# Four small factors moved from VectorE to ScalarE, and a new order of the products in two split sums

**Profiler page.** One profiled execution on the slowest core, in us unless ns is written; L12 is line 12 of the kernel. 1 busy time (PEld: TensorE's weight loads), 2 busy tenths in 40 slices (PEclk: granted clock), 3 DMA queues, 4 the chain that ended last, 5 costly groups with the idle time before them and its releaser, 6 DMA issues. The chain is left out here.

```text
span 2821.8 us, 56096 instructions
## 1 busy us (share of the span) xinstructions
PE 2744.6 (97%) x21448; PEld 1896.0 (67%) x21448; DVE 2084.5 (74%) x3362; ACT 1496.3 (53%) x2098; POOL 1820.5 (65%) x1534
## 2 busy tenths in 40 slices
PE   7999989999999999999999999999999999979999
PEld 6776646666676766676766667676667676655665
DVE  6899967777777777777777777777777777778552
ACT  4777755555555555555555555555555555532221
POOL 3344346777677777677777767777767777745553
PEclk9999999999999999999999999999999999989999
DMA  6555565564555555455556455555645454554331
GB/s 229 197 195 188 182 206 159 145 188 131 183 172 151 171 154 180 142 178 146 171 144 187 131 184 171 154 169 150 185 142 173 146 175 139 165 134 132 99 95 51
DMA packets 573858, 451.03 MB, mean 160 GB/s; under 512 B 25174, under 2 KB 516822, under 8 KB 573598
## 3 DMA queue, kind: packets, MB, share of 16 engines
q1 hardware_dynamic: 571278, 438.78, 50.9%
q0 software_dynamic: 2320, 8.76, 0.9%
HBM read 378.25 MB, written 69.21 MB: 159 GB/s over the span
## 5 line engine op out<-in xcount | busy, mean ns | idle before, releaser
L1567 PE MATMUL p_l<-vt_split,sig 128*128 128x512 f16 x5376 | 1214.1, 379 | 5.3 <-PEq L312 5.3
L1567 PEld LDWEIGHTS p_l<-vt_split,sig 128*128 128x128 f16 x5376 | 517.5, 98 | 567.6 <-issue 8.5
L1176 POOL TENSOR_TENSOR sig<-z,sig 128x512 f16<-128x512 f32 x381 | 544.6, 1451 | 505.4 <-ACT sig L1445 500.5
L1589 PE MATMUL p_d<-y_split,p_split 128*128 128x192 f16 x9216 | 796.3, 247 | 9.7 <-DVE p_split L1272 9.7
L1589 PEld LDWEIGHTS p_d<-y_split,p_split 128*128 128x128 f16 x9216 | 767.4, 98 | 27.1 <-DVE p_split L1272 10.6
L1268 DVE SCALAR_TENSOR_TENSOR p_k<-cheb_tile,fac,p_c 128x1024 f32<-128x1024 f32 x384 | 478.9, 1275 | 309.4 <-PE p_c L1576 306.8
L1272 DVE TENSOR_TENSOR p_split<-p_k,p_split 128x1024 f16<-128x1024 f32 x384 | 591.3, 1540 | 3.4 <-ACT p_split L1455 3.4
L1455 ACT ACTIVATE p_split<-p_k 128x1024 f16<-128x1024 f32 x384 | 404.3, 1053 | 263.9 <-DVE p_k L1268 255.3
L1433 ACT ACTIVATE z<-z 128x1024 f32<-128x1024 f32 x126 | 132.3, 1050 | 335.1 <-DVE z L1259 335.1
L1445 ACT ACTIVATE sig<-z 128x512 f16<-128x512 f32 x381 | 218.0, 619 | 87.3 <-POOL z L1187 81.8
L884 PE MATMUL p_y<-kx,xt 96*128 96x288 f16 x1536 | 205.2, 287 | 20.7 <-DVE kx L583 13.4
(11 more groups left out here) (257 smaller groups left out, 3393.4 us busy)
## 6 DMA issues: line engine op xcount, KB each, us to landing
cheb_tile<-in_cheb SPq DMA_DIRECT2D x384, 512.0 KB, 4.9
share<-in_bs SPq DMA_DIRECT2D x128, 512.0 KB, 3.5
y_scratch<-yt SPq DMA_DIRECT2D x128, 288.0 KB, 2.3
y_split<-y_scratch SPq DMA_DIRECT2D x128, 288.0 KB, 5.2
xf<-in_x SPq DMA_DIRECT2D x16, 768.0 KB, 6.9
cheb_rows<-in_cheb SPq DMA_DIRECT2D x24, 512.0 KB, 4.9
x_res<-in_x SPq DMA_DIRECT2D x128, 96.0 KB, 2.1
x_scratch<-hold SPq DMA_DIRECT2D x128, 96.0 KB, 1.7
```

Of the source, the lines that this page charges most:

```text
L1176: nc.gpsimd.tensor_tensor(sig[:, par, f, 1], src, sig[:, par, f, 0], ALU.subtract).then_inc(s_lo, 1)
L1567: last = nc.tensor.matmul(p_l[:, bank], sig[:, par, f, w, t * P:(t + 1) * P], vt[:, v, x, t], start=(start and t == 0 and w == 0 and x == ...
L1589: last = nc.tensor.matmul(p_d[:, j % 2, 0:C], pkx[:, w, k, t], yx[:, bp, t, m, k * C:(k + 1) * C], start=(t == 0 and k == 0 and w == 0 and ...
```

**Starting point.**

| what | value |
|---|---|
| median of 3 runs | 2824.52 us |
| profiled execution | 2823.59 us, span 2821.8 us |
| mean granted TensorE clock | 0.993 |
| busy, share of the span: PE, DVE, ACT, POOL | 97%, 74%, 53%, 65% |
| first stage, 200 to 300 us: PE, DVE, ACT, POOL busy | 92.22, 93.89, 78.28, 42.01 us |

**Computes.**

```python
# x: (16, 1024, 12, 16) float32; per batch b, with x normalised over its 1024 channels
E = softmax(Ve @ sigmoid(prod_t + be), axis=1)              # 12 x 12 per batch
x_tat = einsum('bnft,btu->bnfu', xp, E)
lhs_s = einsum('bnft,t->bnf', x_tat, W1) @ W2
rhs_s = einsum('f,bnft->btn', W3, x_tat)
prod_s = einsum('bnt,btm->bnm', lhs_s, rhs_s)
S = softmax(Vs @ sigmoid(prod_s + bs), axis=1)              # 1024 x 1024 per batch
rhs_c = einsum('kij,bij,bift->kbjft', cheb, S, x_tat)
out = relu(einsum('kbjft,kfo->bjot', rhs_c, Theta))
# then a residual, and a feed-forward part with a gate over ten experts
```

**Patch.** ScalarE instead of VectorE makes the four parts of `klf`, between its copies of `y(6)` and `y(7)`. On TensorE the six products of a sum come in another order: in `lr_product` those with the high part of `kl` first, then a wait for its low part; in `y` those with the high part of `kx` first, the wait for its low part behind them. The set of products is the same.

```diff
@@ -553,19 +553,9 @@
                         def factors(p, pp, meanwhile):
 
                             dve.wait_ge(s["erep"], p + 1)
+                            wait(dve, s["klf"], 4 * p)
                             nc.vector.tensor_copy(er[:, :, :], p_e[0:HC, 64:96].rearrange("p (h u) -> p h u", h=2)).then_inc(s["er"], 1)
                             dve.wait_ge(s["er"], p + 1)
-                            wait(dve, s["klh"], p)
-                            wait(dve, s["kll"], p)
-
-                            for h in range(2):
-                                nc.vector.scalar_tensor_tensor(klf[:, h, 0:48], w2r[:, :], 1.0, er[:, h, 12:13].broadcast_to([HC, 48]),
-                                                               ALU.mult, ALU.mult).then_inc(s["klf"], 1)
-                                nc.vector.scalar_tensor_tensor(klf[:, h, 64:112].rearrange("p (g u) -> p g u", g=4),
-                                                               er[:, h, 0:12].unsqueeze(1).broadcast_to([HC, 4, T]), 1.0,
-                                                               w3r[:, 0:1].unsqueeze(2).broadcast_to([HC, 4, T]),
-                                                               ALU.mult, ALU.mult).then_inc(s["klf"], 1)
-
                             wait(dve, s["kh"], 2 * p)
                             wait(dve, s["kl"], 2 * p)
                             def base_factor(h):
@@ -753,6 +743,15 @@
                             nc.scalar.activation(xr[:, h, 512 * q:512 * q + 512], p_t[0:HC, q, :],
                                                  ACT.Copy).then_inc(s["cp"], 1)
 
+                        def kl_factors(p):
+                            act.wait_ge(s["er"], p + 1)
+                            wait(act, s["kll"], p)
+                            for h in range(2):
+                                nc.scalar.activation(klf[:, h, 0:48], w2r[:, :], ACT.Copy, scale=er[:, h, 12:13]).then_inc(s["klf"], 1)
+                                nc.scalar.activation(klf[:, h, 64:112].rearrange("p (g u) -> p g u", g=4),
+                                                     er[:, h, 0:12].unsqueeze(1).broadcast_to([HC, 4, T]), ACT.Copy,
+                                                     scale=w3r[:, 0:1]).then_inc(s["klf"], 1)
+
                         def kl_high(p, pp):
                             act.wait_ge(s["klf"], 4 * p + 4)
                             nc.scalar.activation(kl[:, pp, 0], klf[:, :, :], ACT.Copy, scale=K_UP).then_inc(s["klh"], 1)
@@ -853,6 +852,7 @@
                                                  scale=erc[:, 0:1]).then_inc(s["etr"], 1)
                             lr_high(p, 1)
                             y_high(p, 6)
+                            kl_factors(i)
                             y_high(p, 7)
 
                         act.wait_ge(s_rootc, 4)
@@ -863,28 +863,30 @@
                     def _(pe):
                         def lr_product(p, pp, h):
 
-                            n = 0
+                            for m in range(2):
+                                for half in range(2):
+                                    nc.tensor.matmul(p_t[:, h, :], kl[:, pp, 0, half, :], xt[:, pp, m, half, 512 * h:512 * h + 512],
+                                                     start=(m == 0 and half == 0), stop=False)
+                            if h == 0:
+                                pe.wait_ge(s["kll"], p + 1)
                             for half in range(2):
-                                for w, m in ((0, 0), (0, 1), (1, 0)):
-                                    last = nc.tensor.matmul(p_t[:, h, :], kl[:, pp, w, half, :], xt[:, pp, m, half, 512 * h:512 * h + 512],
-                                                            start=(n == 0), stop=(n == 5))
-                                    n += 1
+                                last = nc.tensor.matmul(p_t[:, h, :], kl[:, pp, 1, half, :], xt[:, pp, 0, half, 512 * h:512 * h + 512],
+                                                        start=False, stop=(half == 1))
                             last.then_inc(s["lr"], 1)
 
                         def y(p, pp, t):
                             if p is None:
                                 return
                             wait(pe, s["yl"], 8 * p + t - 1)
-                            n = 0
-                            for half in range(2):
-                                if t == 0:
-                                    pe.wait_ge(s["kl"], 2 * p + half + 1)
-                                for w, m in ((0, 0), (0, 1), (1, 0)):
+
+                            for m, w in ((0, 0), (0, 1), (1, 0)):
+                                for half in range(2):
+                                    if t == 0 and w == 0:
+                                        pe.wait_ge(s["kl" if m else "kh"], 2 * p + half + 1)
                                     for c in range(2):
                                         last = nc.tensor.matmul(p_y[:, t % 2, c, 0:KC // 2], xt[:, pp, w, half, t * P:(t + 1) * P],
                                                                 kx[:, pp, m, half, c * (KC // 2):(c + 1) * (KC // 2)],
-                                                                start=(n == 0), stop=(n == 5))
-                                    n += 1
+                                                                start=(m == 0 and w == 0 and half == 0), stop=(m == 1 and half == 1))
                             last.then_inc(s["y"], 1)
 
                         def transposes(i, par, r):
@@ -960,7 +962,7 @@
                                 if i is None:
                                     pe.wait_ge(s["qt"], 2 * B)
                                     score(0, 0)
-                                pe.wait_ge(s["kll"], p + 1)
+                                pe.wait_ge(s["klh"], p + 1)
                                 pe.wait_ge(s["xtl"], 2 * p + 2)
                                 if i is not None:
                                     pe.wait_ge(s["cp"], 4 * i + 3)
```

**After the run.** The edit hardly moved the run time (+0.19%).

The changed kernel took 2831.37 us (median of 13 executions, 2822.87 to 2840.38). The kernel before, run again beside it on the same chips, took 2827.36 us (13 executions, 2824.05 to 2830.55). The ratio is 1.0019, with a 95% interval of 1.0011 to 1.0027: about 0.2% slower.

A forecast was written before the change was run, and what follows sets the result against it. The first stage was taken as bound by a loop across engines through the Newton chain, not TensorE: 0 to 0.2 us over 15 steps plus about 1 us in the last, some 2 us, gives 2822.5 us; range 2812 to 2828 us.

The forecast's parts named there:

- The forecast of no more than 0.2% either way: Whole kernel: a time within 0.2% of the kernel before, chance 0.61; faster had 0.27, slower 0.12.
- most of the gain turns into a longer wait at y(2): First stage, TensorE: of the 13.4 us waited for kx's low part, most reappears at y(2), waiting for `y_low(0)`.
- the 0.3 us that the prediction gave to y(2) before: First stage, kernel before: y(2) was said to wait 0.3 us a step already for `y_low(0)`.
- A gain of 0 to 0.2 us a step: First stage: shorter loop from moving four factors to ScalarE, 0 to 0.2 us a step over 15 steps.
- The 1 us forecast for the last step: Last step of the first stage: a gain of about 1 us, as no copies stand in the way.
- The factors push the copies and with them the transposes back by 0.8 us: Steps with late `er`: 0.8 us lost, 7 times, for 2830 us; strongest way to slower (slower: chance 0.12).
- kl's high part starts within 0.2 us of its old 258.84: First of two steps shown, ScalarE: kl's high part starts at most 0.2 us from its old time.
- the estimate of 0.6 to 0.8: ScalarE: its four small factor instructions take 0.6 to 0.8 us together.

**Why the prediction was wrong.**

- **The forecast of no more than 0.2% either way held narrowly; the range of 2812 to 2828 us did not.** The time was 2831.37 us, 3.4 us above it. Part of that is the chips: the kernel before, at 2824.52 us when the prediction was made, took 2827.36 us beside the changed one. The ratio of 1.0019 on 2824.52 us would be 2829.9 us, still above the range.
- **Main cause of the loss: TensorE's clock, which falls to half in the first stage of some executions.** In the profiled execution a fall of some 14 us, right behind the waits at y(2) and y(3), made one step 28.0 us long instead of 21.9. Another profiled execution of the same kernel, without a fall, had a span of 2819.9 us against 2828.9; the kernel before had 2821.8. Of the executions that were not profiled only the mean clock is known: over 13 the time goes from 2822.87 us at 0.995 to 2840.38 us at 0.986, and 6 of them were low (a mean granted clock of 0.990 or less), against 2 of 83 executions of the kernel before in the later comparisons. Filling just the waits of y(2) and y(3) with products that nobody reads, which adds work, brought 2823.66 us, a ratio of 0.9996 (0.9987 to 1.0005) to the kernel before, with none of 11 executions low. Filling the new wait in front of the transposes instead, on the same chip, left 6 of 11 low and a ratio of 1.0017 (1.0001 to 1.0032).
- **The step that failed: "most of the gain turns into a longer wait at y(2)", priced at nothing.** As a statement on waits it held: the wait for kx's low part fell from 13.4 to 2.7 us, that for `y_low` rose from 5.1 to 11.9 us (45 to 390 us). At full clock that costs nothing. But the new wait of y(2), 0.41 or 0.75 us, stands right in front of the old 0.31 us of y(3), and there the clock can fall: in both profiles with falls (the changed kernel as it is, and with only the transposes' wait filled), four falls in all, the first slow products are those of y(3) in a step in which y(2) had waited 0.75 us. The sum had no term for the clock. One row was also misread: the 0.3 us that the prediction gave to y(2) before were the wait of y(3). Y(2) had no wait, but no room either, so that its conclusion stood.
- **"A gain of 0 to 0.2 us a step" from moving the factors, some 2 us in all: at full clock the size was right, but by luck.** Eleven steps of the first stage, from the second to the thirteenth writing of `er`, took 244.6 us instead of 246.1, 0.14 us a step, and in the profile without a fall the second stage began at 392.1 us instead of 394.8. But the gain is not the factors': with the new order alone the eleven steps take 243.1 us (243.5 in another profile), with the factors alone 247.5 us. By these the order, credited with nothing, saves about 3 us, and the factors, credited with the gain, cost about 1.4. The 1 us forecast for the last step cannot be told apart: from the sixteenth `er` to the second stage it is 27.4 us before, 28.2 and 26.8 in the two profiles of the changed kernel.
- **"The factors push the copies and with them the transposes back by 0.8 us", the way to slower: the wait is there (0.81 us in the step read, 5.0 us in 7 waits) but does not bring the low clock.** That is what filling it showed: as said above, 6 of 11 executions were still low.
- **"kl's high part starts within 0.2 us of its old 258.84", since on ScalarE the factors stand ahead of the copies: right, counted from `er`.** It came 2.61 us behind `er`, before 2.54, and 2.79 in both in the next step. The four factors took 0.9 us on ScalarE, a little over the estimate of 0.6 to 0.8. VectorE was rid of the four factors, but its next instruction, `kf`, took 2.47 us there instead of about 0.75: whichever came first behind `er` was held while GpSimd's subtraction ran (to 252.71 + 3.41 = 256.12 us).

That the new order in `y` is needed for the low clock is shown as far as counts go: with y's old order and everything else changed, and with the factors alone, 0 of 22 executions were low; with the whole change 9 of 24. The count misses a single fall, as in the profiled execution at 0.992, so that 0 low does not mean no fall. Whether the order suffices stays open. Alone it was low in 2 of 23 executions, one at 2846.26 us, although its wait in front of y(2) is the same 0.75 us; why the factors beside it make the fall more frequent was not found. What the factors alone cost (ratio 1.0017 and, with y's old order, 1.0011, at a usual clock) is only partly their longer steps, and the rest stays open too. In the profile with y's old order (a span of 2827.5 us, before 2821.8) the second stage begins 2.1 us later; the other 3.6 us arise behind it, where the change touches nothing and where the eleven profiles differ by 5.0 us anyway (2426.4 to 2431.4 us). No run isolates this part.

The frequency also differs from session to session: the changed kernel had a ratio of 1.0019 in the first 13 executions and of 0.9998 (0.9985 to 1.0011) in 11 on another chip, where 3 were low. On that chip undoing y's order made the kernel slower (2828.35 us against 2823.66), so there the new order paid, with 3 of 11 low. Most of the loss goes with the falls: of the first 13 executions the 7 that are not low have a median of 2828.8 us, against 2827.36 for the kernel before, and the profiled one with its fall is among them.

**What to carry to other kernels.**

Idle time moved from one place of a latency loop to another is not always free: look at where TensorE's waits come to stand together, not at their sum alone, and at the granted clock of every execution, not of the profiled one alone. A sum of waits that comes out even is a forecast for full clock; add a term for a fall, here some 6 us for a stretch of 14 us, and widen the range upward. Filling a suspected wait with products that nobody reads is a quick test: if more work makes the kernel faster and the low clocks go away with the wait, that wait brought them; filling another wait beside it, as a control, shows that it is not the added work as such.

**What the runs showed of the hardware.**

- The clock fell with no long gap before it: in the profile the waits behind 305 us were 0.21 us at y(0), 0.75 at y(2) and 0.31 at y(3), and TensorE was busy 4.04 of the 5 us ahead of 310 us. The three falls in the profile with the transposes' wait filled came behind the same three waits. In another execution of the same kernel the same waits and 4.14 us of 5 let it stand. The Trainium skill, "TensorE: Matmul & The Clock Gate", section "Part 1: The HAM clock gate", says that the gate watches recent activity and runs free of the kernel's start, so that the same kernel can meet it at another phase. These two profiles agree with that: their eleven steps were alike (244.6 us each), and only one of them met the fall.
- A half-clock stretch costs a little less than half of itself inside this loop: about 14 us at 1.2 GHz made the step 6.1 us longer (28.0 against 21.9). In the worst execution profiled, with three such places, the stage ended some 20 us later (415.4 against 394.8 us).
- VectorE's first instruction with two SBUF operands behind `er` was held while GpSimd's subtraction ran: 1.93 us for a factor of 48 columns before, 2.47 us for `kf` after, where they take about 0.19 and 0.75 otherwise. The Trainium skill, "SBUF — State Buffer", section "Who interferes with whom", says that such an instruction contends with a GpSimd instruction that reads SBUF, that the port pair they share is an exclusive lock, and that the order of issue decides who is blocked. The trace agrees: `kf` ended at 256.73 us (254.26 + 2.47), 0.6 us behind GpSimd's subtraction (256.12).
